# Small activations that load ScalarE's function tables ahead of their first use

## The chip, the cores and the metric

The kernel runs on one core of one Trainium2 chip. TensorE multiplies matrices, VectorE and GpSimd work element by element, ScalarE computes functions such as the square root, the exponential or the gelu, and SyncE issues transfers. Ahead of a function that isn't in ScalarE's current table, the compiler puts an instruction that loads the table (ACT_TABLE_LOAD in the profile). The metric is the device time of one execution in microseconds.

## The reference

The input x is 8 sequences of 256 tokens, 128 numbers each. Four layers follow, each with a norm ahead of it and its result added to x:

```python
x = x + attn_a(_layernorm(x), ...)   # scan over time with a sigmoid gate, then a norm
x = x + ffn(_layernorm(x), ...)      # one shared expert, and one of 8 experts per token
x = x + attn_b(_layernorm(x), ...)   # softmax attention with relative positions
x = x + ffn(_layernorm(x), ...)      # the same experts again
```

An expert is `gelu(x @ w1) * (x @ w2) @ w3`. The router takes, for each token, the expert with the largest of 8 logits.

## The kernel before

Each engine has a program of its own, written out by hand, and the engines wait for one another on semaphores. The 2048 tokens are 16 tiles of 128 rows, and most stages work on NC = 4 blocks c of 512 tokens.

A norm (l = 0, 1, 2, 3 ahead of the layers, l = 4 on the scan's output) runs over the four blocks. VectorE takes the statistics of four tiles (L853) and aggregates them to mean and variance (L856); ScalarE takes the root of the variance (`root`, L1290); VectorE takes the reciprocal and the bias (L862, L864); ScalarE normalises the four tiles (`normalise`, L1296); TensorE turns them (L431); ScalarE copies the turned block to `xT` (`columns`, L1314, or L1330 for l = 4). VectorE aggregates block c + 1 before it takes the reciprocal of block c. On ScalarE `norm_columns` orders this so: root of block c + 1, normalise block c, copy the columns of block c - 1. In its last round (c = NC) only the copy of the last columns is left.

The scan (l = 0): TensorE projects query, key and gate (L452) and spreads the values (L458); ScalarE copies query and key (L1322) and takes the sigmoid of the gate (L1324). VectorE multiplies keys and values (L899) and scans (L908), GpSimd multiplies by the query (L1482), TensorE sums (L468), ScalarE copies the sums (L1327).

An expert layer (`ffn`): TensorE computes the router's logits (L554), for which it needs the columns of all four blocks, ScalarE copies them (L1336), and TensorE turns them (L561). VectorE finds the largest (L963, L969) and works out for each token a slot among the rows sorted by expert (up to L1019). In between VectorE takes its first products of the shared expert (L948). The shared expert runs over blocks 0 to 2 in a loop of ScalarE, with a gelu for each of four parts (L1343), and over block 3 at the layer's end. GpSimd scatters the 16 tiles of rows to their slots with one indirect transfer each (L1491), as soon as the slots are known. When all have landed, SyncE loads the sorted rows, and TensorE turns them (L581) and runs 23 tiles of expert rows (L590, L595, L602, L610), with a gelu (L1351) and a copy (L1356) on ScalarE in a loop.

The attention: TensorE projects (L672, L682) after it has waited once for the columns of all four blocks; ScalarE adds biases and rounds to bfloat16 (L1375 to L1402); VectorE and GpSimd rotate and take remainders (L1141 to L1166, L1518 to L1533). SyncE stores the parts to memory (L369 is its wait for a block, L292 its transfers) and loads them back as stacks for the scores. 64 units follow, with the row maximum on VectorE (L1196, L1200), the exponential on ScalarE (L1422, and L1444 for one further key) and products on TensorE. At the end ScalarE copies the turned result (L1456).

Most waits are written as a call ahead of an instruction. A single wait becomes part of the instruction that follows it, and a table load for that instruction then runs ahead of the wait. In the gelu loop, and at the first root of l = 0 and l = 4, the load runs behind a wait.

Of the kernel before, what the change touches and what calls it, by code (L numbers as in the profile page):

```python
# [8 lines left out]
ACT = mybir.ActivationFunctionType  # L9
# [7 lines left out]
P = 128  # L17
# [9 lines left out]
NC = TOK // CH  # L27
# [58 lines left out]
def build_program(nc, x_in, weights, spread_w, consts, rows, positions, row96,  # L86
                  token_ids, clear_row, w1, w2, w3, w1s, w2s, w3s, out, last_phase=4):
    with ExitStack() as ctx:
        def sb(name, shape, dt=F32):
            return ctx.enter_context(nc.sbuf_tensor(name, shape, dt))  # L90

        def signal(name, start=0):
            return Signal(ctx.enter_context(nc.semaphore(name)), start)
# [15 lines left out]
        w3t = sb("w3t", [P, NE + 1, KI, D])  # L109
        stats = sb("stats", [P, NT, 6])  # L110
        mean_var = sb("mean_var", [P, NT, 2])

        spread = sb("spread", [P, 3, NT])
        cb = sb("cb", [P, 4, P], BF16)
# [86 lines left out]
        consts_cast, ids_set = signal("consts_cast"), signal("ids_set")  # L201
        out_stored = signal("out_stored")
        pad_set = signal("pad_set")
        waits_taken = signal("waits_taken")
        dve_order = signal("dve_order")
        steps = [0]
# [1072 lines left out]
        def _(act):  # L1279
# [4 lines left out]
            def col(j):  # L1284
                return W[:, W_COL + j:W_COL + j + 1]

            def root(l, c):
                here = slice(4 * c, 4 * c + 4)
                act.wait_ge(ln_var[l].sem, ln_var[l].item(c))
                nc.scalar.activation(spread[:, 0, here], mean_var[:, here, 1], ACT.Sqrt,  # L1290
                                     bias=C[:, C_EPS:C_EPS + 1]).then_inc(ln_std[l].sem, 1)

            def normalise(l, c, src, dst):
                act.wait_ge(ln_rstd[l].sem, ln_rstd[l].item(c))
                for n in range(4 * c, 4 * c + 4):
                    ins = nc.scalar.activation(dst(n), src(n), ACT.Identity, scale=spread[:, 1, n:n + 1],  # L1296
                                               bias=spread[:, 2, n:n + 1])
                ins.then_inc(ln_rows[l].sem, 1)

            def norm_columns(l, src, dst, columns):  # L1300


                for c in range(-1, NC + 1):
                    if c + 1 < NC:
                        root(l, c + 1)
                    if 0 <= c < NC:
                        normalise(l, c, src, dst)
                    if c >= 1:
                        act.wait_ge(ln_turned[l].sem, ln_turned[l].item(c - 1))
                        columns(c - 1).then_inc(ln_cols[l].sem, 1)  # L1310

            def stream_columns(l):
                norm_columns(l, lambda n: x[:, n], lambda n: xn[:, n, 0:D],
                             lambda c: nc.scalar.copy(xT[:, c * CH:(c + 1) * CH], PS[:, c]))  # L1314
# [3 lines left out]
            for c in range(NC + 1):  # L1318
                if c < NC:
                    for j, dst in enumerate((qT, kT)):  # L1320
                        act.wait_ge(a_proj.sem, a_proj.item(c * 3 + j))
                        nc.scalar.copy(dst[:, c * CH:(c + 1) * CH], PS[:, 5 + j]).then_inc(a_qk.sem, 1)  # L1322
                    act.wait_ge(a_proj.sem, a_proj.item(c * 3 + 2))
                    nc.scalar.activation(aT[:, c * CH:(c + 1) * CH], PS[:, 7], ACT.Sigmoid).then_inc(a_gate.sem, 1)  # L1324
                if c > 0:
                    act.wait_ge(a_sum.sem, a_sum.item(c * 2 - 1))
                    nc.scalar.copy(yT[:, (c - 1) * CH:c * CH], PS[:, 4]).then_inc(a_y.sem, 1)  # L1327
            act.wait_ge(weights_here.sem, weights_here.moved(1))
            norm_columns(4, lambda n: PS[:, n // 4, (n % 4) * P:(n % 4 + 1) * P], lambda n: yn[:, n],
                         lambda c: nc.scalar.activation(ynT[:, c * CH:(c + 1) * CH], PS[:, 4 + c], ACT.Identity,  # L1330
                                                        scale=col(0), bias=col(1)))
# [40 lines left out]
            def attention():  # L1372
# [42 lines left out]
                def exps(u, k):  # L1415
                    act.wait_ge(s_nmax.sem, s_nmax.item(u))
                    main = PS[:, 2 * (k % 2):2 * (k % 2) + 2].rearrange("p a (b j) -> p (a b) j", b=2)
                    hg = k % HG
                    for a in range(HG):
                        act.wait_ge(s_turn.sem, s_turn.spare(u * 2 + a // 2, 4))  # L1420
                        h = HG * hg + a
                        nc.scalar.activation(pr[:, k % 2, a], main[:, a], ACT.Exp, scale=SCALE,  # L1422
                                             bias=nmax[:, (k // HG) % 2, h:h + 1]).then_inc(s_exp.sem, 1)

                def weight_columns(u, k):
                    for a in range(2):
                        act.wait_ge(s_turn.sem, s_turn.item(u * 2 + a))
                        act.wait_ge(s_av.sem, s_av.spare(u, 2))
                        nc.scalar.copy(prT[:, k % 2, 2 * a:2 * a + 2].rearrange("p a t -> p (a t)"), PS[:, 5 + a])\  # L1429
                            .then_inc(s_col.sem, 1)  # L1430

                def act_unit(i, k, u_min=None):
                    u = i * BODY + k
                    free_run = u_min is None
                    if free_run or 2 <= u_min < UNITS + 2:
                        weight_columns(u - 2, k - 2)
                    if free_run or u_min < UNITS:
                        exps(u, k)
                    if k % HG == 0 and (free_run or u_min >= HG):

                        tile = i * (BODY // HG) + (k - HG) // HG
                        act.wait_ge(t_arg.sem, t_arg.item(tile))
                        par = ((k - HG) // HG) % 2
                        nc.scalar.activation(esm[:, par, 1], esm[:, par, 0], ACT.Exp).then_inc(t_exp.sem, 1)  # L1444
# [6 lines left out]
                last = UNITS // BODY - 1  # L1451
                for k in range(4, BODY + 4):
                    act_unit(last, k, last * BODY + k)
                for c in range(NC):
                    act.wait_ge(b_on_turn.sem, b_on_turn.item(c))
                    nc.scalar.copy(onT[:, c * CH:(c + 1) * CH], PS[:, c]).then_inc(b_on_col.sem, 1)  # L1456

            if last_phase >= 3:
                attention()
# [3 lines left out]

        @block.gpsimd
        def _(pool):
            for sig in [a_read, t_on]:
                pool.sem_inc(sig.sem, sig.start)

# [217 lines left out]
```

## Time and profile before

| what | value |
|---|---|
| time, median of 3 runs | 651.05 us (650.88 to 651.58) |
| the profiled execution, its own time | 651.45 us |
| its span, first to last instruction | 649.6 us |
| mean granted TensorE clock | 0.931 |
| TensorE busy | 548.9 us, 84% of the span |
| VectorE busy | 407.6 us, 63% |
| ScalarE busy | 341.0 us, 52% |
| GpSimd busy | 180.7 us, 28% |

The profile records one execution. Busy time says how long an engine worked, and not whether anything waited for it; the share is a mean over stages with different limits. The granted clock is that of TensorE, 1 for its full speed and 0.5 for half of it.

### The profile page before, as it was taken

How to read it: one execution, taken by the hardware profiler on the slowest of the kernel's cores; microseconds unless marked ns; L12 is line 12 of the kernel's file. 1: busy time of each engine (PE TensorE's matmuls, PEld its weight loads, DVE VectorE, ACT ScalarE, POOL GpSimd, SP SyncE). 2: the span in 40 equal slices, each digit the busy share in tenths (PEclk: the TensorE clock that was granted, in tenths of full speed). 3: DMA queues.
4: the chain of work that ended last, by engine and by line, in shares of the span. 5: the costliest groups of instructions: out<-in, count | busy, mean ns of one | idle time of the engine just before them, and what ended most of it. 6: DMA issues, size and time to landing. Idle time of an engine off the chain costs nothing.

```text
span 649.6 us, 13502 instructions
## 1 busy us (share of the span) xinstructions
PE 548.9 (84%) x4042; PEld 363.6 (56%) x4043; DVE 407.6 (63%) x1022; ACT 341.0 (52%) x734; POOL 180.7 (28%) x232
## 2 busy tenths in 40 slices
PE   2988568979999968364859999999997797999997
PEld 2322163545666545254748878778875354566654
DVE  4799774623333274995749999999995472333323
ACT  6311076223333355753648999999996622233331
POOL 0377600451222303763002121211111035133220
PEclk9999877999999996786789999999999799899999
DMA  8950000022111080249893754685200001211104
GB/s 296 343 99 0 1 1 1 26 57 35 35 36 30 10 159 9 105 154 209 232 137 68 116 81 79 90 120 82 41 3 1 1 21 60 36 34 32 35 10 131
DMA packets 79846, 48.95 MB, mean 75 GB/s; under 512 B 10980, under 2 KB 76066, under 8 KB 79804
## 3 DMA queue, kind: packets, MB, share of 16 engines
q1 hardware_dynamic: 77312, 44.26, 32.4%
q0 software_dynamic: 2496, 4.22, 1.9%
q8 instruction: 19, 0.31, 0.2%
q14 instruction: 19, 0.16, 0.1%
HBM read 32.17 MB, written 17.20 MB: 76 GB/s over the span
## 4 chain that ended last, share of the span: by engine, by line
PE 55%; DVE 17%; issue 8%; ACT 8%; SPq 6%; DMA 4%; POOL 1%; DVEq 0%; ACTq 0%; POOLq 0%
PE PS L610 8%; PE PS L753 7%; PE PS L590 6%; PE PS L595 6%; SPq L292 6%; PE PS L770 4%; PE PS L518 4%; PE PS L602 3%; ACT xn L1296 3%; PE PS L525 3%; DVE PS L899 3%; DVE arena L908 2%; PE PS L710 2%; PE PS L530 2%; DVE stats L853 1%
## 5 line engine op out<-in xcount | busy, mean ns | idle before, releaser
L1422 ACT ACTIVATE arena<-PS,nmax 128x256 f32<-128x256 f32 x256 | 101.3, 488 | 17.1 <-DVE nmax L1200 15.7
L1497 POOL DMA_INDIRECT token_out<-arena,slot_ids x46 | 45.2, 983 | 129.4 <-DVE arena L1055 129.4
L1196 DVE TENSOR_REDUCE mxs<-PS 128x4 f32<-128x1024 f32 x64 | 78.4, 1224 | 2.2
L1429 ACT COPY arena<-PS 128x512 f32<-128x512 f32 x128 | 70.8, 625 | 9.1 <-PE PS L753 9.1
L753 PE MATMUL PS<-C,arena 128*128 128x128 f32 x512 | 70.3, 281 | 1.1 <-ACT arena L1429 0.9
L1356 ACT COPY arena<-PS 128x512 f32<-128x512 f32 x46 | 27.0, 586 | 79.4 <-PE PS L602 79.4
L610 PEld LDWEIGHTS PS<-w3t,arena 128*128 128x128 f32 x368 | 44.5, 191 | 34.4 <-issue 34.4
L1055 DVE COPY arena<-PS 128x128 f32 (+1 forms) x46 | 13.4, 292 | 79.8 <-PE PS L610 79.8
L753 PEld LDWEIGHTS PS<-C,arena 128*128 128x128 f32 x512 | 56.5, 143 | 5.8 <-ACT arena L1422 1.0
L1193 DVE COPY_PREDICATED PS<-msk,PS 128x512 f32<-128x512 uint8 x64 | 44.1, 690 | 19.5 <-PE PS L729 8.9
L610 PE MATMUL PS<-w3t,arena 128*128 x368 | 52.6, 286 | 3.2 <-ACT arena L1356 3.2
L1491 POOL DMA_INDIRECT slot_rows<-xn,slotu x32 | 30.9, 966 | 82.7 <-DVE slotu L1019 73.6
L1482 POOL TENSOR_TENSOR arena<-arena 128x512 f32<-128x512 f32 x32 | 40.4, 1266 | 37.8 <-DVE arena L908 34.1
L590 PE MATMUL PS<-w,arena 128*128 x92 | 49.3, 618 | 0.0
L595 PE MATMUL PS<-w,arena 128*128 x92 | 48.0, 604 | 0.0
L1062 DVE TENSOR_TENSOR arena<-arena,PS 128x512 f32<-128x512 f32 x46 | 31.6, 688 | 25.0 <-PE PS L595 18.8
L1351 ACT ACTIVATE arena<-PS 128x512 f32<-128x512 f32 x46 | 27.5, 597 | 36.8 <-PE PS L590 36.8
L518 PEld LDWEIGHTS PS<-w3t,arena 128*128 128x128 f32 x256 | 33.7, 200 | 21.5 <-DVE arena L948 15.4
L431 PE MATMUL PS<-C,xn 128*128 128x128 f32 x80 | 19.6, 392 | 30.9 <-ACT xn L1296 30.9
L770 PE MATMUL PS<-arena 128*32 128x128 f32 x1024 | 41.4, 279 | 0.5 <-DVE arena L1241 0.5
L1343 ACT ACTIVATE arena<-PS 128x512 f32<-128x512 f32 x32 | 18.6, 597 | 44.2 <-PE PS L525 43.0
L518 PE MATMUL PS<-w3t,arena 128*128 128x128 f32 x256 | 37.1, 291 | 4.9 <-DVE arena L948 4.5
(155 smaller groups left out, 1057.8 us busy)
## 6 DMA issues: line engine op xcount, KB each, us to landing
arena<-query_parts SPq DMA_DIRECT2D x32, 192.0 KB
query_parts<-arena SPq DMA_DIRECT2D x12, 384.0 KB, 3.9
w<-w_dram SPq DMA_DIRECT2D x2, 2048.0 KB, 14.3
arena<-query_parts SPq DMA_DIRECT2D x32, 128.0 KB
arena<-key_parts SPq DMA_DIRECT2D x8, 384.0 KB
slot_rows<-crow SPq DMA_DIRECT2D x2, 1483.5 KB, 12.1
arena<-slot_rows SPq DMA_DIRECT2D x46, 64.5 KB, 1.9
w3t<-w_dram SPq DMA_DIRECT2D x8, 256.0 KB, 6.4
```

The source lines that it names most:

```text
L518: ins = nc.tensor.matmul(PS[:, 4, t * P:(t + 1) * P], hT[:, k, t * P:(t + 1) * P], w3t[:, NE, k], start=(k == 0 and t == 0), stop=(k == KI ...
L590: nc.tensor.matmul(PS[:, k % 2], xrT[:, k], w12[:, e, 0:INTER], start=True, stop=True).then_inc(e_gate[f].sem, 1)
L595: nc.tensor.matmul(PS[:, 2 + k % 2], xrT[:, k], w12[:, e, INTER:2 * INTER], start=True, stop=True).then_inc(e_up[f].sem, 1)
L610: ins = nc.tensor.matmul(PS[:, 7, 0:P], ehT[:, k % 2, j * P:(j + 1) * P], w3t[:, e, j], start=(j == 0), stop=(j == KI - 1))
L753: ins = nc.tensor.transpose(PS[:, 5 + a // 2, ((a % 2) * QT + j) * P:((a % 2) * QT + j + 1) * P], pr[:, k % 2, a, j * P:(j + 1) * P], ident)
L770: ins = nc.tensor.matmul(PS[VW * a:VW * (a + 1), 7, 0:P], vring[:, par, j, h * VW:(h + 1) * VW], prT[:, k % 2, a, j * P:(j + 1) * P], star ...
L1193: nc.vector.copy_predicated(main[:, :, qt * P:(qt + 1) * P], msk[:, qt], PS[:, 4].rearrange("p (a j) -> p a j", a=HG)).then_inc(s_pick.sem, 1)
L1196: nc.vector.tensor_reduce(mxs[:, k % 2], main, AX_X, ALU.max).then_inc(s_max.sem, 1)
L1422: nc.scalar.activation(pr[:, k % 2, a], main[:, a], ACT.Exp, scale=SCALE, bias=nmax[:, (k // HG) % 2, h:h + 1]).then_inc(s_exp.sem, 1)
L1429: nc.scalar.copy(prT[:, k % 2, 2 * a:2 * a + 2].rearrange("p a t -> p (a t)"), PS[:, 5 + a])\
L1482: nc.gpsimd.tensor_tensor(zb[:, e], qT[:, bass.ts(c, CH)], hb[:, e % 4], ALU.mult)\
L1497: pool.indirect_dma_start(token_out[:, :], bass.IndirectOffsetOnAxis(ap=slot_ids[:, s:s + 1], axis=0), er[:, s], None, bounds_check=TOK - ...
```

## The change

A tile `scrap` of two numbers per partition is added, set to 1 by GpSimd as its first instruction. A helper `ready(func)` issues one activation of a single column of it, which makes the compiler place the table load of `func` there. It is called seven times: for the square root at ScalarE's start; for the sigmoid, gelu, exponential and gelu in the last round of the norms l = 0, 1, 2 and 3, ahead of the wait for the last block's columns; for the square root after the last sigmoid of the scan; and for the square root after the last unit of the attention. The root of l = 2 has no such call ahead of it.

```diff
+        scrap = sb("scrap", [P, 2])
...
+        scrap_set = signal("scrap_set")
...
+            def ready(func):
+
+                nc.scalar.activation(scrap[:, 1:2], scrap[:, 0:1], func)
+
+            act.wait_ge(scrap_set.sem, scrap_set.item(0))
+            ready(ACT.Sqrt)
...
+            next_func = {0: ACT.Sigmoid, 1: ACT.Gelu, 2: ACT.Exp, 3: ACT.Gelu}
+
             def norm_columns(l, src, dst, columns):
                 for c in range(-1, NC + 1):
                     if c + 1 < NC:
                         root(l, c + 1)
                     if 0 <= c < NC:
                         normalise(l, c, src, dst)
+                    if c == NC and l in next_func:
+                        ready(next_func[l])
                     if c >= 1:
                         act.wait_ge(ln_turned[l].sem, ln_turned[l].item(c - 1))
                         columns(c - 1).then_inc(ln_cols[l].sem, 1)
...
                     nc.scalar.activation(aT[:, c * CH:(c + 1) * CH], PS[:, 7], ACT.Sigmoid).then_inc(a_gate.sem, 1)
+                if c == NC - 1:
+                    ready(ACT.Sqrt)
                 if c > 0:
...
                     act_unit(last, k, last * BODY + k)
+                ready(ACT.Sqrt)
                 for c in range(NC):
...
         def _(pool):
+            nc.gpsimd.memset(scrap[:], 1.0).then_inc(scrap_set.sem, 1)
```

## Rows read from the trace of the kernel before

**Rows 1.** ScalarE's groups: line, operation, shapes, count | busy us, mean ns | idle before.

```profile
L1351 ACT ACTIVATE arena<-PS 128x512 f32<-128x512 f32 x46 | 27.5, 597 | 36.8 <-PE PS L590 36.8
...
L1343 ACT ACT_TABLE_LOAD x6 | 7.7, 1283 | 12.4 <-PE PS L525 12.4
...
L1290 ACT ACT_TABLE_LOAD x4 | 5.1, 1283 | 7.3 <-DVE mean_var L856 7.2
...
L1444 ACT ACTIVATE esm<-esm 128x16 f32<-128x16 f32 x16 | 3.7, 233 | 0.0
```

**Rows 2.** Time line, first norm and gate: start, us, what, count [idle before <-releaser].

```profile
5.41 1.28 ACT L1290 ACT_TABLE_LOAD   x1 [5.41 <-DVE mean_var L856]
6.12 0.38 DVE L856 BATCH_NORM_AGGREGATE mean_var<-stats 128x2 f32<-128x6 f32 x4
...
7.03 0.18 DVE L862 RECIPROCAL spread<-spread 128x4 f32<-128x4 f32 x1 [0.54 <-ACT spread L1290]
...
16.25 0.59 ACT L1314 COPY xT<-PS 128x512 f32<-128x512 f32 x1 [0.73 <-PE PS L431]
...
17.95 0.59 ACT L1322 COPY arena<-PS 128x512 f32<-128x512 f32 x1 [1.12 <-PE PS L452]
...
19.48 1.28 ACT L1324 ACT_TABLE_LOAD   x1
...
20.73 1.46 DVE L899 TENSOR_TENSOR PS<-arena,PS 128x512 f32<-128x512 f32 x2 [6.01 <-PE PS L458]
20.78 0.60 ACT L1324 ACTIVATE arena<-PS 128x512 f32<-128x512 f32 x1
```

**Rows 3.** Time line of VectorE, norm of the scan's output.

```profile
83.83 0.38 DVE L856 BATCH_NORM_AGGREGATE mean_var<-stats 128x2 f32<-128x6 f32 x4
84.73 0.18 DVE L862 RECIPROCAL spread<-spread 128x4 f32<-128x4 f32 x1 [0.52 <-ACT spread L1290]
```

**Rows 4.** Time line, start of the first expert layer: ScalarE, TensorE's weights, VectorE.

```profile
105.55 0.59 ACT L1314 COPY xT<-PS 128x512 f32<-128x512 f32 x1 [1.28 <-PE PS L431]
...
106.19 0.18 PEld L554 LDWEIGHTS PS<-xT,W 128*32 128x32 f32 x2 [0.55 <-ACT xT L1314]
...
110.02 0.69 DVE L948 TENSOR_TENSOR arena<-arena,PS 128x512 f32<-128x512 f32 x1 [0.35 <-ACT arena L1343]
```

**Rows 5.** Time line, scatter of the first expert layer: ScalarE, GpSimd, TensorE.

```profile
120.33 1.28 ACT L1343 ACT_TABLE_LOAD   x1 [3.10 <-PE PS L525]
...
121.19 1.14 POOL L1491 DMA_INDIRECT slot_rows<-xn,slotu  x1 [42.55 <-DVE slotu L1019]
...
140.31 0.96 POOL L1491 DMA_INDIRECT slot_rows<-xn,slotu  x1 [0.30 <-issue]
...
144.69 0.45 PE L581 MATMUL PS<-C,arena 128*128 128x128 f32 x1 [3.85 <-issue]
```

**Rows 6.** Time line, third norm, attention's start and end: ScalarE and TensorE.

```profile
247.46 0.59 ACT L1314 COPY xT<-PS 128x512 f32<-128x512 f32 x1 [0.74 <-PE PS L431]
...
248.10 8.06 PE L672 MATMUL PS<-xT,W 128*128 128x512 f32 x12 [0.68 <-ACT xT L1314]
...
312.01 1.57 ACT L1422 ACTIVATE arena<-PS,nmax 128x256 f32<-128x256 f32 x4 [7.21 <-DVE nmax L1200]
...
495.92 1.56 ACT L1456 COPY xT<-PS 128x512 f32<-128x512 f32 x3 [2.63 <-PE PS L819]
```

**Rows 7.** The chain of waits, end of the first blocks' rotation: start, us, what.

```profile
282.41 0.02 SPq L369
```

**Rows 8.** Windows: stretch, length, busy us of five engines, granted clock, transfers' share, GB/s.

```profile
80.00:97.00 17.00, 12.30 (x68) 10.75 (x64) 11.27 (x65) 12.90 (x32) 0.00 (x0) 0.72 0.00 0
...
145.00:149.00 4.00, 4.00 (x15) 2.75 (x15) 1.18 (x3) 0.60 (x1) 0.00 (x0) 0.67 0.66 57
...
300.00:338.00 38.00, 23.30 (x244) 19.10 (x243) 21.59 (x37) 20.69 (x48) 3.80 (x12) 0.77 0.95 203
...
552.00:557.00 5.00, 5.00 (x14) 2.83 (x13) 1.02 (x3) 0.60 (x1) 0.00 (x0) 0.50 0.50 42
```

## Prediction

> **What bounds the kernel now.** I read the groups of ScalarE's instructions first, to count the table loads. There are twelve: six on L1343, four on L1290 [rows 1], one each on L1324 and L1422. Each takes 1.28 us, so 15.4 us of ScalarE's time are at stake. But a load is worth only what the engines behind it wait for. So the second view was the time line of all engines around each load, with one question every time: when the load goes, which instruction is late next? The reader should look at the idle time in brackets on a row and at what ended it.
>
> Four kinds of place come out. In the first norm (l = 0) and in the norm of the scan's output (l = 4) VectorE sits idle until the root behind the load [rows 2, 3]. At the sigmoid, TensorE's product for VectorE is ready almost together with the sigmoid [rows 2]. In the expert layers the loop's first load keeps VectorE idle for 0.35 us [rows 4], and its second and third lie under GpSimd's scatter of token rows [rows 5]. The loads ahead of the exponentials and of the fourth norm already lie in a wait.
>
> **How many loads go.** The gelu of L1343 is in a loop of three rounds, so its load runs three times a layer. The gelu of L1351, in the loop behind it, runs 46 times with no load at all [rows 1]: a loop that is entered with its table carries none. With a gelu ahead of it the first loop is entered in the same way. So I expect 8 loads instead of 12, beside seven small activations. Their price isn't shown; the nearest row is the 128x16 exponential of L1444 at 0.23 us [rows 1]. I bound it by 0.1 and 0.3 us and take 0.23; with its load, one call is 1.51 us.
>
> **First norm.** The load starts at 5.41. With the table loaded while ScalarE waits for x (5 us, which also cover the wait for GpSimd's memset), the root runs at 5.41. VectorE is late next: it ends the second block's mean and variance at 6.50 (6.12 + 0.38), and only then takes the reciprocal, which stood at 7.03 after 0.54 us of idling [rows 2]. So 0.53 us are won, not 1.28. From there ScalarE is busy up to the last normalise, and TensorE follows it.
>
> The sigmoid's table now comes ahead of the last column copy. ScalarE was idle 0.73 us there, so the copy at 16.25 comes 0.78 us late; the copy behind it was idle 1.12 us, which takes that in [rows 2]. The load at 19.48 goes. VectorE's first product began at 20.73, when TensorE's was there, and takes about 0.7 us; the sigmoid ended at 21.38. They nearly tie, so 0 to 0.15 us more are won. For the stage I take 0.6; ends 0.3 (if TensorE's clock rises at a fixed time, not with its work) and 0.78.
>
> **Norm l = 4.** The same picture: the second aggregate is done at 84.21, the reciprocal stands at 84.73 after 0.52 us of idling for the root [rows 3]. Won: 0.52. The path then runs over TensorE at a granted clock of 0.72 [rows 8], where an earlier start can be worth half; ends 0.3 and 0.6. The load itself goes into ScalarE's long wait in the scan and costs nothing there.
>
> **Expert layers.** The load is drawn ahead of the last column copy, before which ScalarE idled 1.28 us [rows 4]. With 1.51 us put there the copy comes 0.23 us late. TensorE's last router product waits for exactly this copy (its weights at 106.19 [rows 4]), so the routing starts up to 0.23 us late. In return the 0.35 us in which VectorE waited for the gelu go. Net 0.12 a layer, ends 0.05 and 0.35 (the upper if the router's other products hide the lateness); 0.25 for both.
>
> The other four loads in the loops I cost at nothing. What hides them is the scatter: sixteen indirect transfers on GpSimd, from 121.19 to 141.27, released by VectorE's slot numbers, which need only the first round; the second load, at 120.33, and the third come after these. TensorE was done early and idle 3.85 us until 144.69, when the scattered rows were back [rows 5]. The chain of waits calls this stretch "issue" and goes on through the loads, which misleads: the wait is for a transfer that it doesn't show. Without the loads TensorE waits about 2.5 us longer. If that cover were gone, 4 x 1.28 = 5.1 us would come out.
>
> **Third norm (l = 2).** Here the change costs. ScalarE idled 0.74 us ahead of the last column copy at 247.46, and 1.51 us are put there: 0.77 us late. TensorE waits for all four columns before its first attention projection at 248.10, and idled for this copy [rows 6]. VectorE's rotations follow, and the store queue waits for them at 282.41 [rows 7], so the lateness reaches the transfers. The load that goes in exchange ran ahead of 7.21 us of idling [rows 6]: nothing comes back. Loss 0.77, ends 0.5 and 0.85.
>
> **Fourth norm.** The root's load goes ahead of the copies at 495.92, before which ScalarE idled 2.63 us [rows 6]; 1.51 us fit, and it was hidden before: 0. The root of l = 2 keeps its load.
>
> One rule speaks against the change. At the sigmoid the load ends at 20.76 and the activation begins at 20.78 [rows 2], so nothing stands between them. The Trainium skill, page "ScalarE: Activation LUTs", section "What ACT_TABLE_LOAD costs", puts a switch at 1283 ns for the load and about 1380 ns for a drain beside it. The trace agrees with the first and shows no second. By the page the three late copies on the path would each be 1.38 us later, 4.1 us in all, and the kernel would end near 654.6 (an estimate).
>
> **Sum.** 0.6 + 0.52 + 0.25 - 0.77 = 0.60 us won. The profiled execution took 651.45 us, a span of 649.6 and 1.85 around it; it would come to 650.85. It lies 0.4 us above the median of 651.05, from which the prediction starts: **650.45 us**. All the favourable ends make 0.78 + 0.6 + 0.7 - 0.5 = 1.6 us (649.45), all the others 0.3 + 0.3 + 0.1 - 0.85 = -0.15 (651.2).
>
> **Rivals.** (a) The clock after the longer wait. In the first expert layer TensorE restarted at a mean granted clock of 0.67 over 4 us, in the second at 0.50 over 5 us [rows 8]: 1.3 and 2.5 us lost. The change lengthens the wait ahead of it, and either loss may follow in either layer. Both like the first: 649.25. Both like the second: 651.65. The rows favour neither side.
>
> (b) The scatter is not the bound and the loop's loads count: 645.3. The chain of waits speaks for it, the 3.85 us of idling against it.
>
> (c) The late projections are taken in before 338 us, where transfers are busy 0.95 of the time [rows 8]: 649.7. Against it stands that the store queue first waits for VectorE.
>
> (d) The slower side. The new scrap tile is allocated ahead of the arena and moves its start; from 300 to 338 us the transfers into and out of the arena are the bound. For each twentieth that they lose by the new place, 38 x 0.95 / 20 = 1.8 us go: 652.25. It decides from some 6% on. No row shows one transfer at two places, so the loss stands between nothing and this. The Trainium skill, "DMA: Bandwidth & Descriptors", section "How a descriptor splits into AXI transactions", would have such a loss: a descriptor that starts off a 256-byte boundary takes more beats, for 512 bytes some 17 instead of 16 (an estimate).
>
> (e) The loops keep their loads beside the new one. Then the copies are late and the 0.35 us are not won: 651.15.
>
> **Chances.** The sum as worked out 0.48; (a) 0.12 on the fast side, 0.12 on the slow; (b) 0.05; (c) 0.08; (d) 0.10; (e) 0.05. About 0.2%, 1.3 us, can be told from no change by a measurement of this kernel. Faster than 649.75: (b), nearly all of (a)'s fast side, half of (c), a sixth of the sum's own cases: 0.29. Slower than 652.35: over half of (d), a little of (a) and of the drain: 0.12. Left out of the range are (b) and the far part of (d): 648.8 to 652.3.
>
> **What would show it.** Eight loads, one of them ahead of each gelu loop; the first normalise 0.5 us earlier; the first attention projection 0.77 us later against its norm; the scatter unchanged, and TensorE's wait behind it near 6.4 us. The prediction falls if that wait stays near 3.9 us while the layer gets shorter, if a small activation takes over 0.5 us, or if the transfers between 282 and 338 us get longer.

## The result, and the profile after

The changed kernel is slower: 661.62 us in the median of 6 runs (659.12 to 663.35), against 650.92 us of the kernel before, timed beside it (6 runs, 649.12 to 651.58). The ratio is 1.0164, with a 95% interval of 1.0142 to 1.0185. The forecast of 650.45 us missed by 11 us, and the time lies outside its range.

The page of the changed kernel shows first where the time went. Its profiled execution took 663.35 us, with a span of 661.5 us. Busy time of each engine stands with its share of the span; a queue's line gives packets, megabytes, and the time of its packets as a share of 16 transfer engines' span.

```profile
PE 551.5 (83%) x4042; PEld 366.4 (55%) x4043; DVE 407.0 (62%) x1022; ACT 337.5 (51%) x737; POOL 180.9 (27%) x233
...
q1 hardware_dynamic: 77312, 44.26, 36.2%
```

The same queue in the kernel before:

```profile
q1 hardware_dynamic: 77312, 44.26, 32.4%
```

The compute engines worked as long as before: TensorE 2.6 us more, ScalarE 3.5 us less, which is what the removed loads and the new activations come to. The queue moved the same number of packets and the same bytes, but its packets took 36.2% of 661.5 us, 239.5 us, where they took 32.4% of 649.6 us, 210.5 us. So the place to look at is the transfers.

The next rows show where TensorE begins the scores of the second sequence, with its own stacks. First the kernel before (start, us, engine, line, what, count, and in brackets the idle time and what ended it), then the changed kernel.

```profile
338.38 0.39 PE L710 MATMUL PS<-arena 97*128 97x256 bf16 x1 [7.85 <-DMA arena<-query_parts]
```

```profile
348.37 0.39 PE L712 MATMUL PS<-arena 97*128 97x256 bf16 x1 [12.44 <-DMA arena<-query_parts]
```

TensorE starts 9.99 us later and waits for a load into the arena. The windows over the stretches in which such loads run (length, busy us of five engines, granted clock, transfers' share, GB/s) say why. Before:

```profile
292.00:302.00 10.00, 5.86 (x30) 5.86 (x31) 6.88 (x10) 3.11 (x6) 5.54 (x8) 0.66 1.02 163
328.00:334.00 6.00, 2.53 (x33) 1.89 (x30) 3.24 (x9) 4.63 (x12) 0.85 (x2) 1.00 1.04 149
```

After, with the first expert layer's restart, which is needed below, as the first row:

```profile
145.00:149.00 4.00, 4.00 (x9) 1.83 (x8) 0.89 (x2) 0.60 (x1) 0.00 (x0) 0.51 0.45 39
...
292.00:302.00 10.00, 5.22 (x24) 5.22 (x25) 7.51 (x11) 3.75 (x8) 4.91 (x5) 0.69 1.05 130
328.00:334.00 6.00, 6.00 (x87) 4.99 (x85) 5.66 (x11) 5.87 (x16) 0.41 (x1) 1.00 1.15 104
```

The transfer engines are just as full (a share of about 1), but move 130 GB/s instead of 163, and 104 instead of 149. A stretch of the clock doesn't hold quite the same transfers in both kernels, so the packets themselves are the better measure: the trace has a record of each. During the attention the queue has 32,304 packets of 512 bytes in either kernel, nearly all of them rows of the stacks; one took 52.7 ns in the mean before and 67.6 ns after, 28% more. Spread over 16 engines that is 30 us, which accounts for the 29 us above. The 7,680 packets of 1024 bytes, which are the stored parts, took 46.3 and 47.7 ns. The rest of the loss is read from the chain of waits inside the attention. Before:

```profile
362.22 0.88 PE PS L753 x8
...
380.54 1.14 PE PS L753 x8
...
491.54 1.12 PE PS L753 x8
```

After:

```profile
337.06 11.19 DMA arena<-query_parts
350.26 1.71 PE PS L755 x8
...
372.92 0.88 PE PS L755 x8
...
383.28 1.44 issue
...
392.83 1.15 PE PS L755 x8
...
503.82 1.12 PE PS L755 x8
...
656.15 1.17 PE PS L520 x8
```

The lateness is 10.0 us at the second sequence's first unit, 10.7 at 372.92 (before: 362.22), 12.3 at 392.83 (before: 380.54), after one more wait of 1.44 us at 383.28 whose releaser the profile doesn't name (TensorE stops there between two products of one group). From there to 503.82 it stays 12.3, and the second expert layer gives back 0.4 (656.15, before 644.25). Everything ahead of 282 us is level with before or ahead of it, but for the third norm's 0.65 us.

What the change was to do at ScalarE it does. ScalarE's groups after, to be set beside [rows 1]:

```profile
L1291 ACT ACT_TABLE_LOAD x7 | 9.0, 1283 | 1.5 <-PEq L1692 1.4
...
L1291 ACT ACTIVATE scrap<-scrap 128x1 f32<-128x1 f32 x7 | 1.4, 203 | 0.1
...
L1299 ACT ACT_TABLE_LOAD x1 | 1.3, 1283 | 0.0
```

There are eight loads instead of twelve, and a small activation takes 0.203 us.

### The profile page after: what moved, and what is told of

The parts are those of the page before. It is cut to its first block, busy times and chain, and to the rows that moved or that the text cites. A ratio compares the mean times of both kernels' runs of the same rounds, so it can differ in the third digit from the quotient of the medians.

```text
span 661.5 us, 13506 instructions
## 1 busy us (share of the span) xinstructions
PE 551.5 (83%) x4042; PEld 366.4 (55%) x4043; DVE 407.0 (62%) x1022; ACT 337.5 (51%) x737; POOL 180.9 (27%) x233
## 3 DMA queue, kind: packets, MB, share of 16 engines
q1 hardware_dynamic: 77312, 44.26, 36.2%
## 4 chain that ended last, share of the span: by engine, by line
PE 56%; DVE 16%; issue 8%; ACT 7%; SPq 7%; DMA 4%; POOL 0%; DVEq 0%; ACTq 0%; POOLq 0%
PE PS L612 7%; SPq L294 6%; PE PS L755 6%; PE PS L592 6%; PE PS L597 6%; PE PS L772 4%; PE PS L520 4%; PE PS L532 3%; PE PS L527 3%; PE PS L604 3%; ACT xn L1305 3%; DVE PS L901 3%; DVE arena L910 2%; DVE stats L855 2%; PE PS L712 2%
## 5 line engine op out<-in xcount | busy, mean ns | idle before, releaser
L612 PEld LDWEIGHTS PS<-w3t,arena 128*128 128x128 f32 x368 | 44.5, 191 | 34.9 <-issue 34.9
L520 PEld LDWEIGHTS PS<-w3t,arena 128*128 128x128 f32 x256 | 35.1, 204 | 17.4 <-DVE arena L950 9.0
```

The source lines that it names most:

```text
L520: ins = nc.tensor.matmul(PS[:, 4, t * P:(t + 1) * P], hT[:, k, t * P:(t + 1) * P], w3t[:, NE, k], start=(k == 0 and t == 0), stop=(k == KI ...
L612: ins = nc.tensor.matmul(PS[:, 7, 0:P], ehT[:, k % 2, j * P:(j + 1) * P], w3t[:, e, j], start=(j == 0), stop=(j == KI - 1))
```

## The experiments

**Is it the tile's place?** The new tile of 8 bytes per partition is allocated ahead of the arena. I take it that tiles are placed in steps of 32 bytes, so that the arena starts 32 bytes further on; no trace holds the addresses, but `b_loads32` below, which shifts by 32 bytes inside the arena, loses as much. Three kernels part the place from the activations: the change with the tile moved behind the arena, and the kernel before with nothing but an unused tile ahead of the arena, of 8 and of 64 bytes.

```diff
 e1_scrap_behind (against the changed kernel)
-        scrap = sb("scrap", [P, 2])
         stats = sb("stats", [P, NT, 6])
...
         arena = sb("arena", [P, 24700])
+        scrap = sb("scrap", [P, 2])
 b_shift32 (against the kernel before)
         mean_var = sb("mean_var", [P, NT, 2])
+        spacer = sb("spacer", [P, 2])
 b_shift64
+        spacer = sb("spacer", [P, 16])
```

> The change with its scrap tile allocated behind the arena, so that the arena keeps its old place; all seven small activations stay. Theory 'placement' (the transfers into and out of the arena got slower because it starts 32 bytes further on): the loss in the stretch 282 to 350 us and the 2 us in the attention loop go, the store of 384 KB lands after 3.9 us again and not 4.9, and the kernel ends at 650.5, between 649.3 and 651.5. Rival 'order' (the small activations, above all the one ahead of the exponentials, shift ScalarE and the store queue so that transfers collide): 660 to 662, as the changed kernel.

> The kernel before with an unused tile of 8 bytes where the change has its scrap tile, and no small activation. Placement: slower by 11 to 12 us, 661 to 663, with the same stretched transfers as in the changed kernel. Order: as before, 651.

> The kernel before with an unused tile of 64 bytes there. Under placement it tells how coarse the boundary is: if only 64-byte boundaries count, 651; if the boundary is 128, 256 or 512 bytes, as slow as with 32 bytes, 661, or by my guess a little less. Order: 651.

| kernel | median us (lowest to highest, runs) | ratio to before | 95% interval |
|---|---|---|---|
| e1_scrap_behind | 650.22 (648.56 to 651.2, 12) | 1.0001 | 0.9986 to 1.0016 |
| b_shift32 | 661.52 (659.63 to 663.43, 6) | 1.0173 | 1.0144 to 1.0202 |
| b_shift64 | 657.54 (656.46 to 659.5, 4) | 1.0115 | 1.008 to 1.0151 |

The kernel before, timed beside them, had a median of 649.85. An unused tile costs the kernel before as much as the whole change cost, and the change without the shift costs nothing that can be measured. The profile of e1_scrap_behind agrees: queue, window and first score with the second stacks are those of before, and its stores of 384 KB land after 4.0 us (3.9 before, 4.9 in the changed kernel).

```profile
q1 hardware_dynamic: 77312, 44.26, 32.4%
```

```profile
292.00:302.00 10.00, 5.25 (x32) 5.06 (x32) 7.45 (x11) 3.68 (x8) 5.24 (x7) 0.66 1.02 164
```

```profile
338.24 0.39 PE L712 MATMUL PS<-arena 97*128 97x256 bf16 x1 [8.69 <-DMA arena<-query_parts]
```

**Which step counts?** Two more unused tiles, of 128 and 256 bytes, again ahead of the arena in the kernel before.

```diff
 b_shift128
+        spacer = sb("spacer", [P, 32])
 b_shift256
+        spacer = sb("spacer", [P, 64])
```

> The kernel before with an unused tile of 128 bytes ahead of the arena. If the places that count lie 256 bytes apart, still slower than before, 655 to 659 (64 bytes gave 657.5); if 128 bytes apart, 651.

> The kernel before with an unused tile of 256 bytes there. If 256 bytes are the step: as before, 650 to 651. If only the arena's old place was good for another reason (512 bytes, or the place of some other tile against it): slower, 655 or more.

| kernel | median us (lowest to highest, runs) | ratio to before (650.6) | 95% interval |
|---|---|---|---|
| b_shift128 | 658.11 (655.87 to 660.02, 4) | 1.013 | 1.0087 to 1.0173 |
| b_shift256 | 651.2 (649.26 to 654.01, 10) | 1.0014 | 0.9992 to 1.0036 |

A shift of 256 bytes costs nothing that can be measured, although everything behind the tile lies elsewhere; shifts of 32, 64 and 128 all cost. So it is the place within 256 bytes and not the new neighbourhood. The packets of 512 bytes say the same: 62.8 and 62.3 ns in the profiles of b_shift64 and b_shift128, 51.8 in that of b_shift256.

**Loads or stores?** Both go through the arena: SyncE stores the parts in rows of 1024 bytes (512 numbers in bfloat16) and loads the stacks in rows of 512 bytes (256 numbers). Two kernels shift the one by 32 bytes and leave the other at its old place within 256 bytes, with the arena at its old start. To make room, the values behind the stacks move by 256 bytes in both, and the second half of the parts by 256 bytes in b_loads32; b_shift256 shows no cost of such a shift.

```diff
 b_stores32 (against the kernel before)
+        used[0] += 8
         pb = cut(NC, 12, CH, dt=BF16)
...
+        used[0] += 64
         vals = cut(NT, D)
 b_loads32
-        pb = cut(NC, 12, CH, dt=BF16)
+        halves = []
+        for _ in range(2):
+            halves.append(cut(2, 12, CH, dt=BF16))
+            used[0] += 64
+
+        class Halves:
+            def __getitem__(self, at):
+                return halves[at[1] // 2][(at[0], at[1] % 2) + at[2:]]
+
+        pb = Halves()
...
+        used[0] += 8
         stacks = cut(2, 3, H, SEQ, dt=BF16)
...
+        used[0] += 56
         vals = cut(NT, D)
```

> The kernel before; inside the arena, whose start stays, only the parts that are stored to memory (rows of 1024 bytes, read from the arena) start 32 bytes further on; the stacks that are loaded back keep their place. If the stores carry the loss before the attention: the stores of 384 KB land after 4.9 us instead of 3.9, and 2 to 5 us of the 11 are lost. If the loads carry it: within 1 us of before.

> The kernel before; only the stacks that are loaded into the arena (rows of 512 bytes) start 32 bytes further on; the parts that are stored keep a 256-byte start. If the loads carry it: most of the 11 us, 657 to 661, with the loss of some 2 us in the attention loop, where only loads run, among them. If the stores carry it: within 1 us of before.

| kernel | median us (lowest to highest, runs) | ratio to before (650.6) | 95% interval |
|---|---|---|---|
| b_stores32 | 651.02 (645.87 to 653.96, 12) | 1.0012 | 0.9984 to 1.0039 |
| b_loads32 | 660.53 (659.24 to 664.22, 6) | 1.0172 | 1.0133 to 1.0211 |

The loss comes with the loaded stacks: shifted alone they cost 1.0133 to 1.0211, and the shifted stores cost nothing that can be measured (0.9984 to 1.0039). The windows and the first score of b_loads32:

```profile
292.00:302.00 10.00, 4.74 (x22) 4.74 (x23) 7.99 (x11) 4.23 (x8) 4.49 (x4) 0.68 1.03 134
328.00:334.00 6.00, 6.00 (x85) 4.87 (x87) 5.62 (x12) 5.86 (x17) 0.41 (x1) 1.00 1.10 97
```

```profile
347.84 0.39 PE L721 MATMUL PS<-arena 97*128 97x256 bf16 x1 [12.70 <-DMA arena<-query_parts]
```

and of b_stores32:

```profile
292.00:302.00 10.00, 4.30 (x25) 4.30 (x26) 8.44 (x12) 4.28 (x8) 4.10 (x3) 0.66 0.94 155
328.00:334.00 6.00, 4.95 (x68) 3.76 (x65) 5.56 (x13) 6.00 (x16) 0.95 (x3) 1.00 0.95 151
```

```profile
339.21 0.39 PE L712 MATMUL PS<-arena 97*128 97x256 bf16 x1 [6.26 <-DMA arena<-query_parts]
```

The stores themselves do land later where they are read off their old place, as expected if they carried the loss: 4.8 us in the median in b_stores32 against 3.9 before. In the seven profiles with the parts at their old place within 256 bytes this row has 3.9 to 4.3, in the five others 4.8 to 5.0.

```profile
query_parts<-arena SPq DMA_DIRECT2D x12, 384.0 KB, 3.9
```

```profile
query_parts<-arena SPq DMA_DIRECT2D x12, 384.0 KB, 4.8
```

But little waits for it. From the first attention projection to the first score with the second stacks b_stores32 takes 89.26 us (249.95 to 339.21), inside the 89.06 to 90.28 of the six profiles in which loads and stores both keep their place. With the loads shifted by 32 bytes it is 98.63 to 101.33 us in three profiles, by 64 bytes 97.40, by 128 bytes 94.34. One expectation missed: b_loads32 was to lose some 2 us in the attention loop, and lost 1.2 from the second sequence's first unit, at 349.73 us, to the unit at 391.16 (before: 340.26 and 380.54).

In b_loads32 a score product takes as long as before (298 ns in the mean of 128, before 295 ns), so it isn't TensorE's reading of the shifted stacks.

**What are the activations worth at their right place?** Three versions of e1_scrap_behind: without the exponential's, with those of the norms alone (root, sigmoid, root), and with those of the two gelus alone.

```diff
 e1_no_exp (against e1_scrap_behind)
-            next_func = {0: ACT.Sigmoid, 1: ACT.Gelu, 2: ACT.Exp, 3: ACT.Gelu}
+            next_func = {0: ACT.Sigmoid, 1: ACT.Gelu, 3: ACT.Gelu}
 e_norms
-            next_func = {0: ACT.Sigmoid, 1: ACT.Gelu, 2: ACT.Exp, 3: ACT.Gelu}
+            next_func = {0: ACT.Sigmoid}
...
                     act_unit(last, k, last * BODY + k)
-                ready(ACT.Sqrt)
 e_gelu
-            ready(ACT.Sqrt)
...
-            next_func = {0: ACT.Sigmoid, 1: ACT.Gelu, 2: ACT.Exp, 3: ACT.Gelu}
+            next_func = {1: ACT.Gelu, 3: ACT.Gelu}
...
-                if c == NC - 1:
-                    ready(ACT.Sqrt)
...
-                ready(ACT.Sqrt)
```

> As the change with the scrap tile behind the arena, and without the small activation ahead of the exponentials (the table is loaded at its old place). Prediction's step on the third norm: the 0.77 us that this activation costs come back, so 0.6 to 0.8 us below the run with it: 649.8. Rival (the lateness is taken in by the transfers): no difference.

> Scrap tile behind the arena; of the seven small activations only three stay: the square root at the start, the sigmoid ahead of the last columns of the first norm, and the square root after the last sigmoid. The steps on the first norm and on l = 4: 0.6 + 0.52, so 1.1 us below the kernel before, 649.9 (0.998 to 0.999), with the first normalise 0.5 us and VectorE's reciprocal of l = 4 0.5 us earlier against its stage, and the expert layers as before. Rival (TensorE's clock rises at its own time and takes the first gain back): 0.5 us or nothing.

> Scrap tile behind the arena; only the two gelus ahead of the expert layers stay. The step on the expert layers: 0.25 us below the kernel before, within its noise (0.999 to 1.001), two loads of the loops' six left, GpSimd's scatter at 1.26 us a transfer, and TensorE's wait behind it about 1 us longer than before, as in the run of all seven. Rival (the loop's loads count): 5 us less, 0.992.

| kernel | median us (lowest to highest, runs) | before | ratio | 95% interval |
|---|---|---|---|---|
| e1_no_exp | 649.67 (647.49 to 650.87, 12) | 649.85 | 0.9987 | 0.9971 to 1.0004 |
| e_norms | 649.54 (646.74 to 650.74, 12) | 650.76 | 0.9978 | 0.9957 to 0.9999 |
| e_gelu | 650.68 (648.6 to 653.88, 12) | 650.76 | 0.9995 | 0.9976 to 1.0014 |

The groups of ScalarE in e_gelu show that with the two gelu activations alone the loops' six loads go and two come in their place (eight are left). They bring nothing that can be measured:

```profile
L1298 ACT ACT_TABLE_LOAD x4 | 5.1, 1283 | 7.4 <-DVE mean_var L858 7.4
...
L1291 ACT ACT_TABLE_LOAD x2 | 2.6, 1283 | 0.0
...
L1335 ACT ACT_TABLE_LOAD x1 | 1.3, 1283 | 0.0
...
L1433 ACT ACT_TABLE_LOAD x1 | 1.3, 1283 | 0.0
```

In e_norms all twelve loads are still there, six of them in the gelu loops, and yet it is the only version whose interval lies below 1, if barely:

```profile
L1357 ACT ACT_TABLE_LOAD x6 | 7.7, 1283 | 12.4 <-PE PS L527 12.4
```

The exponential's activation, taken away in e1_no_exp, is seen in the third norm: TensorE's idle time ahead of the first attention projection is 1.34 us in e1_scrap_behind and 0.68 in e1_no_exp, as before [rows 6]. First e1_scrap_behind:

```profile
248.81 2.93 PE L674 MATMUL PS<-xT,W 128*128 128x512 f32 x3 [1.34 <-ACT xT L1326]
```

then e1_no_exp, whose norm ran 0.49 us later (243.16 for 242.67):

```profile
248.63 2.93 PE L674 MATMUL PS<-xT,W 128*128 128x512 f32 x3 [0.68 <-ACT xT L1326]
```

The medians of the two differ by 0.55 us, which their intervals alone don't tell apart. The lowest ratio measured is that of e_norms, 0.22% below the kernel before (0.01% to 0.43%), which the intervals don't tell from that of e1_no_exp; its median is some 12 us below the changed kernel's.

## Why the prediction was wrong

**The step that failed is the cost of the added tile.** The sum had no term for it. Rival (d) named the mechanism, gave it a chance of 0.10 and a price of 1.8 us for each twentieth of the transfers' rate. Measured, the shift alone costs 1.73% of 649.85, 11.2 us (9.4 to 13.1). Its mechanism was right, for the transfers into the arena. What failed is its size, above all the loss per row, and its chance. The prediction's own sign of being wrong, longer transfers between 282 and 338 us, is what the rows show.

- *The loss per row.* Rival (d) reckoned with a twentieth, and by the Trainium skill with a sixteenth. The packets of 512 bytes took 28% longer (67.6 ns for 52.7). At rival (d)'s own price, 36.1 us of full transfers, 28% come to 10 us (an estimate), so this term accounts for most of the miss. The Trainium skill, "DMA: Bandwidth & Descriptors", section "How a descriptor splits into AXI transactions", says that a transaction starts on a 256-byte boundary. The runs agree with its sign and its step: 32, 64 and 128 cost, 256 doesn't. I took its count of beats (17 for 16); its count of transactions, three for two where a row of 512 bytes starts off the boundary, would be up to half as much again (an estimate). The measured 28% lie between the two, and why they do isn't shown. For the rows of 1024 bytes that are stored from off the boundary the same count would be five for four; their packets took 47.6 ns for 46.3 in b_stores32, 3% more, with no loss of time that can be measured, and there the measurement decides.
- *The stretch.* Only 300 to 338 us was counted. The first stacks' loads begin at about 290 us (before), and in the changed kernel the first score with them is already 6.0 us late (313.72 for 307.72), 0.65 of it from the third norm; the second stacks bring it to 10.0. That the loads of the third and later sequences cost the other 2.3 us, in the attention loop, isn't shown: b_shift32, with the same shift, is 11.7 us late at the second sequence's first unit and 11.5 at 392.07 (before: 340.26 and 380.54), so it loses nothing there, b_loads32 loses 1.2, and neither has a wait like that at 383.28. The rows of b_shift32:

```profile
350.05 0.39 PE L711 MATMUL PS<-arena 97*128 97x256 bf16 x1 [12.19 <-DMA arena<-query_parts]
```

```profile
351.94 1.67 PE PS L754 x8
...
392.07 1.14 PE PS L754 x8
```

Put together, the sum's 650.45 and 11.2 us for the place give 661.7, next to the measured 661.62. That this adds up so closely is partly luck, since several smaller terms were off in both directions:

- *Eight loads, and the loops' loads gone:* right. The loads in the loops were worth nothing that can be measured, as said (e_gelu: 0.9976 to 1.0014, where 5 us less would be 0.992).
- *A small activation:* 0.203 us measured, 0.23 taken. In the time line after, the load of the first gelu goes from 103.60 to 104.88 and the small activation begins at 104.89, so again no drain stands behind a load, as in [rows 2].

```profile
103.60 1.28 ACT L1291 ACT_TABLE_LOAD   x1
104.89 0.20 ACT L1291 ACTIVATE scrap<-scrap 128x1 f32<-128x1 f32 x1
105.00 0.57 ACT L1326 COPY xT<-PS 128x512 f32<-128x512 f32 x1
```

- *First norm, 0.53 us:* right in the stage. The roots no longer run behind a load, and the first normalise starts at 6.91 (before: 7.44). But in this execution it was given back at once: TensorE's first six projections took 4.62 us, where they had taken 3.70. VectorE's first product of keys and values began at 21.12 us, where it had begun at 20.73. Kernels without any of the activations show the same lengths, and the last section tells what they go with.

```profile
5.54 0.30 ACT L1299 ACTIVATE spread<-mean_var,C 128x4 f32<-128x4 f32 x1 [2.69 <-DVE mean_var L858]
...
6.91 1.65 ACT L1305 ACTIVATE xn<-x,spread 128x128 f32<-128x128 f32 x4
```

- *Norm l = 4, 0.52 us:* right. The reciprocal now follows the second block's aggregate at once, where VectorE had idled for 0.52 us [rows 3]:

```profile
84.19 0.38 DVE L858 BATCH_NORM_AGGREGATE mean_var<-stats 128x2 f32<-128x6 f32 x4
84.48 0.14 DVE L864 RECIPROCAL spread<-spread 128x4 f32<-128x4 f32 x1
```

- *Expert layers, 0.12 us each:* too small up to the scatter, and then lost. The second norm's first normalise is 0.69 us earlier than before (97.28 in the chain after, 97.97 before), the scatter 1.25 us earlier, so the layer's start won 0.56 us and not 0.12. The scatter went on at the same pace, as said, but TensorE's wait behind it is 4.85 us and not near 6.4. TensorE's last product ahead of the wait ended 2.4 us earlier (138.40 for 140.84), but the scatter ended earlier too.

```profile
119.94 1.15 POOL L1507 DMA_INDIRECT slot_rows<-xn,slotu  x1 [40.94 <-DVE slotu L1021]
...
143.25 0.45 PE L583 MATMUL PS<-C,arena 128*128 128x128 f32 x1 [4.85 <-issue]
```

- *The clock behind that wait:* TensorE restarts 1.44 us earlier than in [rows 5], and runs at a mean granted clock of 0.51 from 145 to 149 us (the row of 145:149 above), where it had 0.67 [rows 8]. By 226.9 us both kernels are level. This is rival (a) on its slow side, but its cause wasn't the longer wait: e_gelu waits longest, 5.00 us, and has 0.66 in the same window, and b_stores32, with the order of before and a wait of 3.62 us, has 0.50:

```profile
145.00:149.00 4.00, 3.74 (x12) 2.87 (x13) 1.18 (x3) 0.00 (x0) 0.00 (x0) 0.50 0.69 66
```

- *Third norm, a loss of 0.77 us:* right in place and sign, 0.66 us more idle time measured. The projection starts at 248.75 after 1.34 us of idling, against 248.10 after 0.68 [rows 6], with the norm level (242.61 for 242.63).

```profile
248.75 2.93 PE L674 MATMUL PS<-xT,W 128*128 128x512 f32 x3 [1.34 <-ACT xT L1326]
```

- *The other rivals:* the scatter was the bound, so (b) falls, with e_gelu as its test. The loops lost their loads, so (e) falls. The projections' lateness reached the store queue's wait (282.41 in [rows 7], 283.05 after). Whether it would have reached the end, against (c), stays open: in e1_scrap_behind the first score with the second stacks comes at 338.24 us, no later than before (338.38), though the first projection came 0.71 us later; and e1_no_exp isn't clear of the noise.

What the seven activations are worth without the shift lies within what can be told: the forecast was 0.6 us won; the ratio of e1_scrap_behind, 0.9986 to 1.0016, is anything from 0.9 us won to 1.0 us lost.

What stays open: what the wait at 383.28 us is, which neither of the two other profiles with the loads shifted by 32 bytes has; and whether 32, 64 and 128 bytes differ. The intervals touch (1.0144 to 1.0202, 1.008 to 1.0151, 1.0087 to 1.0173); the packets, one profile each, lean to a larger loss at 32 bytes (67.5 to 68.7 ns in three kernels) than at 64 and 128 (62.8 and 62.3).

## What to carry to other kernels

A tile of a few bytes is not free where it moves what lies behind it: before adding one, see whether a buffer that many short rows are loaded into moves by a multiple of 256 bytes or not at all, and put the small tile behind it. A table load is worth moving where an engine idles for its result in the rows (the norms here, 1.2 us between the medians, barely clear of the noise), and not where it stands in the list of ScalarE's groups (four loads fewer in the expert layers, nothing that can be measured). When a mechanism on the slow side has no row to bound it, let the range take in the far row: a loss of a quarter on a transfer that bounds 50 us is 12 us.

## What the runs showed of the hardware

- **The place of a load's rows.** The loads of the query, key and position parts bring 32,256 rows of 512 bytes into the stacks, 2,016 for each of 16 engines. A packet of that size took 51.5 to 54.0 ns in the mean in the seven profiles with the stacks at their old place within 256 bytes, and 67.5 to 68.7 ns in the three with a shift of 32 bytes: some 15 ns more for each row, which is 30 us on each engine and as much as the queue's packets took longer (239.5 us less 210.5). The queue's share follows the loads: 36.5% in b_loads32, 32.2% in b_stores32. The same shift on rows of 1024 bytes that are stored costs 1 ns a packet, but they land 0.5 to 1.1 us later.
- **The length of TensorE's slow start.** TensorE's clock has two levels, 1.2 GHz (half speed) and 2.4 GHz. The first six projections at the kernel's start, the same matmuls in the same order, took 3.70 us in the profile of before and 4.10, 4.16, 4.82, 4.92, 5.12 and 5.29 us in the six kernels that keep its order of work. The row of before, and that of the change:

```profile
16.00 3.70 PE L452 MATMUL PS<-xT,W 128*128 128x512 f32 x6
```

```profile
15.47 4.62 PE L454 MATMUL PS<-xT,W 128*128 128x512 f32 x6
```

  The trace's record of the granted clock begins, at full speed, at 17.92 us in the first of these and at 19.24 in the second, 1.92 and 3.77 us after the row's start; ahead of it nothing is recorded, and a window there reads 1.00. TensorE's first products, the turns of the norm's blocks, run from 9.23 us on (before), with gaps of 0.55 to 1.09 us. If TensorE ran at half speed up to there, the six projections come to 2.7 us at full speed in both (1.92 / 2 + 1.78, 3.77 / 2 + 0.85), and so they do in all twelve profiles: 2.72 to 2.74 us, with the rise between 17.92 and 21.42 us. So the slow start is half speed (an inference from these sums), and the rise doesn't follow the first norm's earlier start: with the norms' activations it lies at 19.24 to 20.07 us, without them at 17.92 to 21.42. Work that starts 0.53 us earlier and ahead of the rise gains half of that, some 0.27 us (an estimate), if the rise stays; the prediction's low end for the stage, 0.3, had this case. 1.6 us come and go there between profiles of the same work, three times what the first norm wins, and one profile can't show whether that gain lasts.
